# First expert stage in rounds, in one block with the second attention

## The chip, the cores and the metric

One core of a Trainium2 chip runs the whole kernel in a single launch. The metric is the device time in microseconds (us). A core has TensorE (PE; PEld is its weight load), VectorE (DVE), ScalarE (ACT), GpSimd (POOL) and SyncE (SP), which here only issues transfers; sixteen DMA engines serve all queues. SBUF is the on-chip memory, PSUM holds what TensorE writes.

## The reference

Two layers over 16 batches (b = 0 to 15) of L = 512 tokens of width D = 128, T = 8192 tokens in all. Each layer normalises its input and adds an attention and an expert network to it:

```python
xn = _layernorm(x)
x = x + _L0_attn_ref(xn, ...) + _L0_ffn_ref(xn, ...)   # 4 heads, 2 kv heads; 16 experts, 2 per token
xn = _layernorm(x)
x = x + _L1_attn_ref(xn, ...) + _L1_ffn_ref(xn, ...)   # 16 heads of 8, 4 kv heads; 8 experts, 1 per token

# _L0_ffn_ref
w, idx = jax.lax.top_k(softmax(xt @ Wr + br), 2); w = w / sum(w)
h = gelu(xt @ W1[e] + b1[e], approximate=False)        # 128 -> 256
o = h @ W2[e] + b2[e]                                   # 256 -> 128
y = xt + sum over the two chosen e of w * o
```

## The kernel before

It has four stages, each a block of its own with barriers around it, and in a block each engine works through a list of instructions written out by hand, with semaphores between the engines.

- `layer0_attention`: the first attention, batch by batch. It also picks each token's two experts and scatters the normalised rows to a DRAM tensor `xs`, in which each of the E0 = 16 experts has a region of REG = T + 256 rows; a token's slots are expert region plus running count (`slots`, `k.run0`). Slots and weights of a batch go to a DRAM tensor `meta`. SyncE puts zeros behind each region's last row (`zero_tails`). `GroupTable.compute` works out the table of NG0 = 80 groups of GRP = 256 rows in expert order: for each group its first row in `xs` and its expert's weights. Groups beyond the live ones read a spare region.
- `expert_ffn(..., 0, ...)`: the first expert stage. A turn j of TensorE is: transposes of group j + 2 (`rows_of`, L986), up products of group j + 1 (`up`, L998), down products of group j (`down`, L1008). ScalarE applies Gelu (L1029), VectorE copies the transposes out (L1064) and adds the bias (L1086). Eight buffers each for rows, weights and results. SyncE loads rows (L896), ScalarE's queue stores results to `ys` (L1038) and loads weights (L1033). In `ys` the groups lie one after the other, so GpSimd (`move_slots`) rewrites all slots from regions to places in `ys`; then it builds 2 MB of pad rows, and SyncE writes pads and slots to DRAM.
- `layer1_attention`: the second attention. For each batch GpSimd gathers the 8 x 128 result rows from `ys` (L1333), `combine` adds them with their weights to the base, then come statistics (DVE), the rstd chain (`norms`, POOL), normalised rows, transposes, projection (L1855), its copies (ACT, L1519), `rotate`, columns of q and k (L1840), their splits in three bf16 parts (`k_parts`, `q_parts`), and through DRAM the stacks `kex` and `qst` (`k_stack`, `q_stack`, seven transfers each on SyncE). `score_max` (L1828) with `row_max` (L1592) finds each row's maximum ahead of the scores: AHEAD = 8 steps of two. `shift` puts the negated maxima into `qst`. Then the body of a batch has 16 steps: scores (L1798), exponentials (L1496), values (L1811). The body of batch b also holds the preparation of batch b + 2. Batch 0, and most of batch 1, are prepared ahead of the first body; there VectorE does for batch 0 what GpSimd does for the others.
- `expert_ffn(..., 1, ...)`: the second expert stage, 40 groups.

The transposes, projections and columns of the second attention share one PSUM bank `ps_j`, and a variable `free` carries the wait for whoever reads it.

The order ahead of the first body, on TensorE:

```python
free = x_rows((xn_ready, 1), 0, 0)
free = project(free, 0, 0, 0)
...
free = ranks(free, 0, 0)
for m in range(AHEAD):
    for j in range(2):
        score_max(0, 0, 2 * m + j)
...
bodies(pe, body)
```

## Time and profile before

| what | us |
|---|---|
| median of 3 runs | 1650.42 (1649.47 to 1655.25) |
| the profiled execution, its span | 1651.9 |
| first attention | 0 to 346 |
| first expert stage | 346.7 to 508 |
| preparation of the second attention | 508 to 592.9 |
| second attention, 16 bodies | 592.9 to 1444 |
| second expert stage | 1461 to 1642 |

The span is from the first to the last instruction of one profiled execution; here it lies 1.5 us above the median of the runs. TensorE's records cover 1455.9 us (88%) of it, VectorE's 1180.7, ScalarE's 946.4, GpSimd's 833.9.
### The profile page before, as it was taken

The numbers are of one execution on the slowest core, as the hardware profiler recorded it, in microseconds if no ns is written. First come the engines' busy times: TensorE is split into PE (matmuls) and PEld (weight loads), VectorE is DVE, ScalarE is ACT, GpSimd is POOL, SyncE is SP. The second block draws the span as 40 slices with busy tenths as digits, with TensorE's granted clock in tenths as the row PEclk, the third lists the DMA queues.
The fourth block names the chain that finished last, engine by engine and source line by source line (L and its number), as shares of the span: only waits on it lengthen the run. The fifth ranks groups of instructions, "written<-read, shape, count | busy, mean of one in ns | idle before, by whom it ended". The sixth has DMA issues, their size and how long they took to land. (4 is left out here: it accounts for less than half of the span.)

```text
span 1651.9 us, 30013 instructions
## 1 busy us (share of the span) xinstructions
PE 1455.9 (88%) x9488; PEld 716.9 (43%) x9488; DVE 1180.7 (71%) x3123; ACT 946.4 (57%) x1805; POOL 833.9 (50%) x941
## 2 busy tenths in 40 slices
PE   3999999969993279999999999999999999849996
PEld 1444444469993123333333333333333332239996
DVE  3688777833334568899889998899989998514443
ACT  2565556524441147777777778777777777612221
POOL 4688888743003463556555655556565620114443
PEclk9999999979997569999999999999999999969998
DMA  1111211289995111122112221122212210347771
GB/s 38 46 56 54 64 56 49 80 242 298 304 296 145 57 56 46 56 77 73 55 55 65 78 61 54 57 75 73 59 55 62 70 51 13 108 155 239 236 241 58
DMA packets 144965, 165.76 MB, mean 100 GB/s; under 512 B 29073, under 2 KB 115217, under 8 KB 142649
## 3 DMA queue, kind: packets, MB, share of 16 engines
q1 hardware_dynamic: 92377, 74.76, 15.2%
q10 hardware_dynamic: 38608, 58.62, 11.6%
q0 software_dynamic: 13824, 30.47, 6.0%
q8 instruction: 78, 1.28, 0.3%
q14 instruction: 78, 0.64, 0.1%
HBM read 111.93 MB, written 51.30 MB: 99 GB/s over the span
## 5 line engine op out<-in xcount | busy, mean ns | idle before, releaser
L1592 DVE TENSOR_REDUCE c_mx<-c_ps_mx 128x1 f32<-128x512 f32 x1024 | 649.8, 683 | 89.6 <-PE c_ps_mx L1828 82.1
L1496 ACT ACTIVATE c_pt<-c_ps_e 128x512 f32<-128x512 f32 x1024 | 567.1, 601 | 189.9 <-PE c_ps_e L1798 176.3
L1798 PE MATMUL c_ps_e<-c_qst,c_kex 74*128 74x512 bf16 (+1 forms) x1024 | 347.7, 388 | 3.5 <-ACT c_pt L1496 1.9
L1811 PE MATMUL c_ps_v<-c_pt,c_vp 128*32 128x512 f32 x2048 | 274.5, 608 | 1.1 <-ACT c_pt L1496 0.7
L1333 POOL DMA_INDIRECT c_gy<-ys,mt x128 | 124.2, 970 | 276.5 <-PE c_ps_v L1811 129.9
L1828 PE MATMUL c_ps_mx<-c_kex,c_qst 64*128 64x512 bf16 x1024 | 204.6, 396 | 57.9 <-DVE c_mx L1592 40.9
L1828 PEld LDWEIGHTS c_ps_mx<-c_kex,c_qst 64*128 64x128 bf16 x1024 | 49.3, 93 | 367.8 <-DVE c_mx L1592 345.3
L998 PE MATMUL f_ps_h<-f_xT,f_w 128*128 128x256 f32 x800 | 197.0, 386 | 0.2 <-DVE f_xT L1064 0.2
L558 ACT ACTIVATE a_pt<-a_ps_s,temp 128x1024 f32<-128x1024 f32 (+3 forms) x128 | 113.1, 884 | 91.3 <-PE a_ps_s L652 86.3
L499 POOL DMA_INDIRECT xs<-a_xn,a_meta x128 | 135.6, 1059 | 38.1 <-issue 35.3
L998 PEld LDWEIGHTS f_ps_h<-f_xT,f_w 128*128 128x128 f32 x800 | 145.4, 194 | 15.9 <-issue 0.6
L1008 PEld LDWEIGHTS f_ps_y<-f_w,f_h 128*128 128x128 f32 x1120 | 144.0, 192 | 6.3
L1008 PE MATMUL f_ps_y<-f_w,f_h 128*128 128x128 f32 x1120 | 144.3, 275 | 0.0
L1426 POOL DMA_INDIRECT rows<-c_row,c_bsl x64 | 63.8, 997 | 158.3 <-PE c_ps_v L1811 127.0
L951 POOL DMA_INDIRECT out<-f_y,f_x x80 | 76.6, 957 | 116.6 <-DVE f_y L1082 104.1
L1798 PEld LDWEIGHTS c_ps_e<-c_qst,c_kex 74*128 74x128 bf16 (+1 forms) x1024 | 78.5, 97 | 130.5 <-ACT c_pt L1496 76.8
L1029 ACT ACTIVATE f_h<-f_ps_h,f_w 128x256 f32<-128x256 f32 x160 | 68.4, 473 | 90.3 <-PE f_ps_h L998 89.4
L1025 ACT ACTIVATE f_g<-f_ps_h 128x256 f32<-128x256 f32 x120 | 46.1, 384 | 123.2 <-PE f_ps_h L998 104.1
L649 PE MATMUL a_ps_s<-a_qT,a_kT 32*128 32x128 f32 (+3 forms) x512 | 106.8, 494 | 0.3
L1086 DVE TENSOR_TENSOR f_y<-f_ps_y,f_w 128x256 f32<-128x256 f32 x80 | 34.0, 425 | 97.8 <-PE f_ps_y L1008 97.8
L1074 DVE TENSOR_TENSOR f_h<-f_ps_h,f_g 128x256 f32<-128x256 f32 x120 | 50.9, 425 | 67.1 <-ACT f_g L1025 67.1
L1811 PEld LDWEIGHTS c_ps_v<-c_pt,c_vp 128*32 128x32 f32 x2048 | 40.4, 108 | 109.6 <-ACT c_pt L1496 57.4
(225 smaller groups left out, 1895.0 us busy)
## 6 DMA issues: line engine op xcount, KB each, us to landing
f_w<-in_we ACTq DMA_DIRECT2D x80, 321.0 KB, 4.4
f_w<-in_we ACTq DMA_DIRECT2D x37, 576.0 KB, 4.5
c_qst<-qparts SPq DMA_DIRECT2D x75, 192.0 KB
f_x<-rows SPq DMA_DIRECT2D x40, 257.0 KB, 3.9
f_x<-xs SPq DMA_DIRECT2D x80, 128.0 KB, 4.4
ys<-f_y ACTq DMA_DIRECT2D x80, 128.0 KB, 4.3
qparts<-c_qp SPq DMA_DIRECT2D x16, 384.0 KB, 2.5
x<-in_x SPq DMA_DIRECT2D x16, 256.0 KB, 3.0
```

The costliest lines, as they stand in the source:

```text
L499: nc.gpsimd.indirect_dma_start(xs_d, bass.IndirectOffsetOnAxis(ap=meta[:, b % 2, c * NT + t:c * NT + t + 1], axis=0), xn[:, b % RX, t, :], ...
L558: nc.scalar.activation(pt[:, kt % 2, 2 * pr:2 * pr + 2, 0:n], ps_s[:, u % 2, :, 0:n], ACT.Exp, bias=k.temp[:, 3:4], scale=k.temp[:, 1:2]). ...
L649: nc.tensor.matmul(ps_s[:, u % 2, j, 0:L - kt * P], kT[r, b % 2, kt * P:(kt + 1) * P], qT[r, b % 2, kt * P:L], start=True, stop=False)
L951: nc.gpsimd.indirect_dma_start(ys_d, bass.IndirectOffsetOnAxis(ap=x[:, q, t, 2 * D:ROW].bitcast(U32), axis=0), y[:, q, t, :], None).then_i ...
L998: last = nc.tensor.matmul(ps_h[u][:, n, :], w[q][:, col:col + P], xT[:, q % 2, :], start=True, stop=True)
L1008: last = nc.tensor.matmul(ps_y[q % 2][:, t * D:(t + 1) * D], h[:, q % 2, c, t * P:(t + 1) * P], w[q][:, col:col + D], start=c == 0, stop=c ...
L1333: nc.gpsimd.indirect_dma_start(gy[:, p, n, :], None, ys_d, bass.IndirectOffsetOnAxis(ap=mt[:, p, n:n + 1], axis=0)).then_inc(gathered[p], 16)
L1496: nc.scalar.activation(pt[:, s % 4, hl, :], ps_e[:, e_bank(64 * b + n)], ACT.Exp, scale=QSCALE).then_inc(exp_done, 1)
L1592: nc.vector.tensor_reduce(mx[:, g % 2, col:col + 1], ps_mx[:, m_bank(64 * b + 2 * m + par)], AX, ALU.max).then_inc(mx_done, 1)
L1798: nc.tensor.matmul(ps_e[:, e_bank(64 * b + n)], kex[rows, p, k_head(hl), kt * P:(kt + 1) * P], qst[rows, p, q_head(g, hl), :], start=True, ...
L1811: last = nc.tensor.matmul(ps_v[32 * hl:32 * (hl + 1), :], vp[:, p, kt, hl, :], pt[:, s % 4, hl, :], start=kt == 0, stop=kt == NT - 1)
L1828: last = nc.tensor.matmul(ps_mx[:, m_bank(64 * b + 2 * m + par)], qst[rows, p, q_head(g, hl), qt * P:(qt + 1) * P], kex[rows, p, k_head(hl ...
```

## The change

The first expert stage and the second attention become one block, `experts0_and_attention1`.

- The groups are in rounds: group 0 of all 16 experts, then group 1 of all, and so on. `RoundTable` numbers the live ones of 32 x 16 cells by a running sum, a comparison with the partition's number, a reduction and two transposing products on TensorE; places behind the live ones read the spare region.
- Slots and weights stay in SBUF (`k.meta`); the DRAM tensor `meta`, `store_meta` and `move_slots` are gone. VectorE works out the place of every row in `ys` beside groups 4 to 24 (`places`). GpSimd gathers batch 0 when 32 groups are stored, batch 1 when 64 are, batch 2 when all are.
- The expert turns are the same in kind, with two PSUM banks for the up products in place of four and one for the transposes in place of two, borrowed from the attention; `pt` lies over the row and weight buffers. Result stores move from ScalarE's queue to SyncE's.
- `beside(j)` on each engine does a piece of batch 0's preparation behind group j; the first eleven of sixteen `score_max` pairs of tiles stand in turns 69 to 79, with two PSUM banks instead of three. The rest, and batch 1's x rows and projection, follow the loop. Batch 1's k and q columns move into body 0, steps 1 and 2, and its preparation of batch 2 is moved some steps later.
- GpSimd does batch 0's arithmetic and the memsets that VectorE did. Pad rows are an input in DRAM and are copied from there: the spare ones in body 2, the tails as before behind the bodies.

The core of the diff (also changed, not shown: the same moves on the waits of `project`, `x_rows` and the copies in body 0):

```diff
@@ class RoundTable (new)
+    def compute(self, dve):
+        nc.vector.memset(self.ones[:], 1.0)
+        c.link(nc.vector.tensor_scalar(self.row0[:], k.iota[:, 0:E0], float(REG), None, ALU.mult))
+        c.link(nc.vector.tensor_tensor(self.cnt[:], self.run[:], self.row0[:], ALU.subtract))
+        c.link(nc.vector.tensor_tensor(self.live[:].rearrange("p (j e) -> p j e", e=E0), k.cell_lim[:].rearrange("p (j e) -> p j e", e=E0),
+                                       self.cnt[:].unsqueeze(1).to_broadcast(by_cell), ALU.is_lt))
+        c.link(nc.vector.tensor_tensor_scan(self.upto[:], self.ones[:], self.live[:], 0.0, ALU.mult, ALU.add))
+        c.link(nc.vector.scalar_tensor_tensor(self.here[:], self.upto[:], k.place[:, 0:1], self.live[:], ALU.is_equal, ALU.mult))
+        c.link(nc.vector.tensor_tensor(self.at[:], k.cell_at[:], self.here[:].unsqueeze(1).to_broadcast([P, 2, CELLS0]), ALU.mult))
+        nc.vector.tensor_reduce(self.cols[:], self.at[:], AX, ALU.add).then_inc(self.cols_ready, 1)
@@ layer0_attention, TensorE
                     values(b, 0)
+                    if not nxt:
+                        gt.transpose_rows(pe, ps_p)
@@ m_bank
-    return n % RING
+    return n % 2 if n < 2 * PRE else (n - 2 * PRE) % RING
@@ experts0_and_attention1, SyncE
+                def beside(j):
+                    if j == 0:
+                        ...
+                        load(0, 0)
+                        load(0, 1)
+                    ...
+                    if j == 58:
+                        put_k(0, 0)
+                    if j == 60:
+                        put_q(0, 0)
+                    if j == 61:
+                        k_stack(sp, 0, 0)
+                    if j == 62:
+                        q_stack(0, 0)
+                for j in range(NG0):
+                    y_store(j)
+                    if j + NBUF < NG0:
+                        x_load(j + NBUF)
+                    beside(j)
                 shift(0, 0, 0)
@@ SyncE, body
+                    if not prev:
+                        shift(i, o, 1)
+                        put_k(i, o + 1)
+                        put_q(i, o + 1)
+                        k_stack(sp, i, o + 1)
+                        shift(i, o, 2)
+                        q_stack(i, o + 1)
@@ GpSimd
-                gather(0, 0, range(2 * NT))
+                stored(2 * E0)
+                gather(0, 0, range(2 * NT))
+                combine(ln, 0, 0)
                 norms(ln, 0, 0)
+                normal_rows(0, 0)
+                ...
+                stored(4 * E0)
                 gather(0, 1, range(2 * NT))
@@ VectorE
+                for j in range(NG0):
+                    if j + 2 < NG0:
+                        f_rows_of(j + 2)
+                    if j > FIRST:
+                        row_max(0, 0, j - FIRST - 1, (0,))
+                    f_down(j)
+                    beside(j)
                 moments(0, 1)
@@ TensorE
-                    pe.wait_ge(mx_done, 64 * b + 2 * m + 1)
+                    pe.wait_ge(mx_done, 64 * b + 2 * m + (2 if b == 0 and m <= PRE else 1))
+                def beside(free, j):
+                    if j == 49:
+                        free = x_rows(free, 0, 0)
+                    if j in (50, 51):
+                        free = project(free, 0, 0, j - 50)
+                    if j == 55:
+                        free = k_columns(free, 0, 0)
+                    if j == 56:
+                        free = q_columns(free, 0, 0)
+                    if j == 58:
+                        free = ranks(free, 0, 0)
+                    if j >= FIRST:
+                        score_max(0, 0, j - FIRST)
+                    if j == 78:
+                        free = max_columns(free, 0, 0, 0)
+                for j in range(NG0):
+                    if j + 2 < NG0:
+                        f_rows_of(j + 2)
+                    if j + 1 < NG0:
+                        f_up(j + 1)
+                    f_down(j)
+                    free = beside(free, j)
+                for m in range(NG0 - FIRST, PRE):
+                    score_max(0, 0, m)
```

(CH0 = 2, PRE = 16, FIRST = 69.)

## Rows read from the trace of the kernel before

**Rows 1.** The page's strip of the granted clock in 40 equal slices, in tenths.

```profile
PEclk9999999979997569999999999999999999969998
```

**Rows 2.** Windows by stage: length, busy us of each engine (instructions), granted clock, DMA share, GB/s.

```profile
406.00:426.00 20.00, 20.00 (x145) 18.97 (x144) 7.55 (x20) 8.69 (x21) 0.00 (x0) 1.00 1.02 304
499.00:506.00 7.00, 7.00 (x50) 6.61 (x49) 2.69 (x7) 2.73 (x8) 0.00 (x0) 1.00 1.10 354
...
512.00:550.00 38.00, 6.66 (x20) 4.48 (x20) 18.30 (x31) 4.24 (x9) 25.97 (x29) 0.51 0.18 46
550.00:565.00 15.00, 0.36 (x8) 0.30 (x8) 4.97 (x27) 0.00 (x0) 6.23 (x11) 0.50 0.35 104
565.00:592.00 27.00, 15.24 (x49) 5.64 (x49) 21.12 (x34) 3.15 (x7) 4.90 (x6) 0.50 0.07 21
```

**Rows 3.** Timeline of expert turns 77 to 79: start, length, engine, line; idle before in brackets.

```profile
501.43 1.03 PE L998 MATMUL f_ps_h<-f_xT,f_w 128*128 128x256 f32 x4
...
503.40 1.03 PE L998 MATMUL f_ps_h<-f_xT,f_w 128*128 128x256 f32 x4
...
504.08 0.86 ACT L1029 ACTIVATE f_h<-f_ps_h,f_w 128x256 f32<-128x256 f32 x2 [1.12 <-PE f_ps_h L998]
...
504.27 1.05 PE L1008 MATMUL f_ps_y<-f_w,f_h 128*128 128x128 f32 x8
...
505.36 0.42 DVE L1086 TENSOR_TENSOR f_y<-f_ps_y,f_w 128x256 f32<-128x256 f32 x1 [1.22 <-PE f_ps_y L1008]
...
506.02 1.95 PE L1008 MATMUL f_ps_y<-f_w,f_h 128*128 128x128 f32 x16
```

**Rows 4.** Timeline ahead of the first body and in it.

```profile
534.33 1.08 PE L1840 MATMUL c_ps_j<-ident,c_xn 128*128 128x128 f32 x4 [26.36 <-DVE c_xn L1749]
...
568.24 0.61 PE L1828 MATMUL c_ps_mx<-c_kex,c_qst 64*128 64x512 bf16 x2 [0.79 <-DVE c_mx L1592]
...
592.94 0.63 PE L1798 MATMUL c_ps_e<-c_qst,c_kex 74*128 74x512 bf16 x1
...
594.23 1.29 DVE L1592 TENSOR_REDUCE c_mx<-c_ps_mx 128x1 f32<-128x512 f32 x2 [3.06 <-PE c_ps_mx L1828]
...
627.16 0.84 PE L1855 MATMUL c_ps_j<-w,c_xnT 128*128 128x200 f32 x4
```

**Rows 5.** Timeline of GpSimd in the preparation of batch 3.

```profile
656.06 0.95 POOL L1333 DMA_INDIRECT c_gy<-ys,mt  x1 [0.30 <-issue]
...
659.40 1.90 POOL L1344 TENSOR_TENSOR c_gy<-c_gy,mt 128x1024 f32<-128x1024 f32 x1 [2.38 <-DMA c_gy<-ys,mt]
...
663.95 0.28 POOL L1381 COPY c_vp<-c_prj 128x128 f32<-128x128 f32 x1
...
668.37 0.24 POOL L1356 TENSOR_SCALAR c_tmp<-c_mv 128x4 f32<-128x4 f32 x1 [3.57 <-DVE c_mv L1688]
...
671.85 3.14 POOL L1408 TENSOR_SCALAR c_xn<-c_x,c_mv,c_rstd 128x128 f32<-128x128 f32 x4
```

**Rows 6.** Timeline of SyncE at the end of the first attention.

```profile
341.24 3.88 SPq L307 DMA_DIRECT2D f_x<-xs  x4
```

**Rows 7.** SyncE's issues by line: number, ns least/median/most.

```profile
L1235 SPq DMA_DIRECT2D c_kex<-kparts x64: 635/665/697, 552.3 to 1343.5; - x64
...
L896 SPq DMA_DIRECT2D f_x<-xs x76: 377/378/707, 347.5 to 494.1; - x76
```

**Rows 8.** Timeline of ScalarE: x copies of batches 2 and 3, one body apart.

```profile
625.29 0.60 ACT L1508 ACTIVATE c_xnT<-c_ps_j 128x512 f32<-128x512 f32 x1 [0.36 <-PE c_ps_j L1840]
...
678.12 0.60 ACT L1508 ACTIVATE c_xnT<-c_ps_j 128x512 f32<-128x512 f32 x1 [0.36 <-PE c_ps_j L1840]
```

**Rows 9.** Windows in the first attention and at the second one's end.

```profile
192.00:198.90 6.90, 5.55 (x30) 2.03 (x26) 6.21 (x9) 5.10 (x6) 6.38 (x4) 1.00 0.08 26
200.00:208.00 8.00, 8.00 (x63) 4.00 (x62) 5.79 (x32) 3.31 (x7) 6.32 (x8) 0.86 0.24 76
...
1440.00:1442.00 2.00, 0.81 (x6) 0.42 (x4) 0.55 (x2) 0.39 (x1) 0.00 (x0) 1.00 0.37 152
```

More of the change, by code:

```diff
@@ L1134, in layer1_attention @@
         sb, ps, sem = allocators(nc, ctx)
-        xb, mt, base_in, meta_in = k.xb, k.mt, k.base_in, k.meta_in
+        xb, base_in = k.xb, k.base_in
+        slot, cell, expert, turn, within = (sb(f"c_{n}", [P, NB, 2 * NT]) for n in ("slot", "cell", "expert", "turn", "within"))
+        upto = sb("c_upto", [P, 2, NB, 2 * NT])
+        rows0 = sb("c_rows0", [P, NB, 2 * NT], U32)
+        place_steps, placed = sem("c_place_steps"), sem("c_placed")
         gy = sb("c_gy", [P, 2, 2 * NT, D])
@@ L1461, in body, with stored @@
                         gather(i, o + 3, (5, 6, 7), 15)
-                gather(0, 0, range(2 * NT))
+                    if not prev:
+                        q_parts(pc, i, o + 2)
+                def stored(upto):
+                    for q in range(NBUF):
+                        pool.wait_ge(f_y_out[q], 16 * (upto // NBUF))
+                nc.gpsimd.memset(ones2[:], 1.0).then_inc(made, 1)
+                nc.gpsimd.memset(kex[0:P // 2, :, KV1 // 2:KV1, :], 0.0).then_inc(made, 1)
+                nc.gpsimd.memset(qst[0:P // 2, :, H1 // 2:H1, :], 0.0).then_inc(made, 1)
+                nc.gpsimd.memset(rcp[:], 0.0).then_inc(exp_done, 2)
+                nc.gpsimd.memset(mx[:], 0.0).then_inc(mx_done, 2)
                 nc.gpsimd.memset(qk[:], 0.0).then_inc(pv, 2)
@@ L1476, in _ @@
                 normal_rows(0, 1)
-                pool.wait_ge(const_in, 48)
                 rotate(0, 1)
-                gather(0, 2, range(2 * NT))
+                stored(NG0)
+                gather(0, 2, range(0, NT))
                 k_parts(pc, 0, 1)
                 q_parts(pc, 0, 1)
+                gather(0, 2, range(NT, 2 * NT))
                 bodies(pool, body)
@@ L1589, in row_max @@
                     dve.wait_ge(mx_ps, 32 * b + m + 1)
-                    for par in range(2):
+                    if b == 0 and m == 0:
+                        dve.wait_ge(mx_done, 2)
+                    for par in halves:
                         col = 8 * par + m % 8
@@ L1745, in _ @@
-                statistics(0, 0)
-                moments(0, 0)
-                dve.wait_ge(rstd_ready, 1)
-                for t in range(NT):
-                    last = nc.vector.tensor_scalar(xn[:, 0, t, :], x1[:, 0, t, :], mv[:, t, 0:1], rstd[:, t:t + 1],
-                                                   ALU.subtract, ALU.mult)
-                last.then_inc(xn_ready, 1)
-                keep_x1(0, 0)
-                dve.wait_ge(const_in, 48)
-                dve.wait_ge(pv, 2)
-                dve.wait_ge(prj_sb, NT)
@@ new lines, in beside @@
+                def beside(j):
+                    places(j - 4)
+                    if j == 45:
+                        statistics(0, 0)
+                    if j == 46:
+                        moments(0, 0)
+                        keep_x1(0, 0)
+                    if j == 53:
+                        choose(0, 0)
+                    if j == 54:
+                        choose_index(0, 0)
+                    if j == 55:
+                        one_hot(0, 0)
+                    if j == 59:
+                        slots(0, 0)
+                    if j > FIRST:
+                        row_max(0, 0, j - FIRST - 1, (1,))
+                    if j == 79:
+                        shifts(0, 0, 0)
+                    if j == 79:
+                        statistics(0, 1)
@@ L1955, in body @@
                         if s == 13 and nxt2:
+                            free = q_columns(free, i, o + 2) if prev else k_columns(free, i, o + 2)
+                        if s == 15 and not prev:
                             free = q_columns(free, i, o + 2)
@@ new lines, in f_up @@
+                def f_up(j):
+                    q = j % NBUF
+                    pe.wait_ge(f_w_in[q], 16 * (j // NBUF + 1))
+                    pe.wait_ge(f_xT_sb, j + 1)
+                    for c in range(CH0):
+                        if j >= 1:
+                            pe.wait_ge(f_h_sb, CH0 * j + c - 1)
+                        nc.tensor.matmul(ps_fh[c][:, 0:GRP], f_w[q][:, c * P:(c + 1) * P], fxT[:, q % 2, :],
+                                         start=True, stop=True).then_inc(f_h_ps, 1)
@@ new lines, in f_down @@
+                def f_down(j):
+                    q = j % NBUF
+                    pe.wait_ge(f_h_sb, CH0 * (j + 1))
+                    if j >= 2:
+                        pe.wait_ge(f_y_sb, j - 1)
+                    for t in range(GT):
+                        for c in range(CH0):
+                            col = F0 + c * D
+                            last = nc.tensor.matmul(ps_fy[j % 2][:, t * D:(t + 1) * D], fh[:, q % 2, c, t * P:(t + 1) * P],
+                                                    f_w[q][:, col:col + D], start=c == 0, stop=c == CH0 - 1)
+                    last.then_inc(f_y_ps, 1)
```

593 lines of the change are left out of this document (310 added, 283 removed).

## The prediction

> **What bounds the kernel now.** I read the page's clock strip first, then the windows by stage, then timelines of the first expert stage, of the stretch behind it and of two batches of the second attention. The strip [rows 1] (40 slices of 41.3 us) falls to 7, 5 and 6 tenths in slices 13 to 15, right behind the first expert stage. The windows [rows 2] say what lies there. At 406 to 426 us TensorE is busy all the time at the full granted clock, and the DMA engines move 304 GB/s. From 512 to 592 us TensorE is busy 6.66 + 0.36 + 15.24 us of 80, at 0.5. This is the preparation of batch 0 of the second attention, a chain through GpSimd, VectorE, ScalarE, DMA and TensorE with nothing beside it. The last matmul of the expert stage ends at 506.02 + 1.95 = 507.97 us [rows 3], the first scores start at 592.94 [rows 4]: 84.97 us, the prize. GpSimd, which begins the chain, has nothing to do at 406 to 426 [rows 2]. So the chain could run earlier, if its input existed. Today it doesn't: groups are in expert order, so batch 0's rows are complete only with the last group.
>
> **What the change does to this.** In rounds, batch 0 can only point into the first 32 of the 80 cells (at most 512 of its rows go to one expert, two groups), batch 1 into the first 64. GpSimd may gather batch 0 when cell 31 is stored. One TensorE turn (a group's two transposes, up and down products) is 1.03 us of up products, 1.05 of down products and the transposes, which overlap; one comes every 1.97 us (503.40 less 501.43) [rows 3]. Counted back from 507.97, turn 31 ends near 413 us, and I give the store 4 to land. Eight gathers at 1.25 us (0.95 and 0.30 between), 2.4 us of landing and the three combining operations (4.6 us, 659.40 to 663.95) [rows 5] give x1 near 434 us; VectorE takes its statistics in turn 45, near 441. The preparation fits, and GpSimd has the time.
>
> **The stage gets longer.** Five terms stand between the 80 turns and the first scores:
> - Products beside the groups, now at the full clock: x transposes, q and k columns at 0.6 each (half of 1.08, rounded up), two projections at 0.84, eleven pairs of maximum products at 0.39 (0.61 at half speed), ranks and one transpose 0.5 [rows 4]: 1.8 + 1.7 + 4.3 + 0.5 = 8.3 us. I charge all of it, since TensorE sets the stage's pace.
> - Waits on helpers: TensorE stands before two projections and the q columns until ScalarE, which first does the next group's two Gelus and a weight issue, has copied the bank: about 0.8 us each. The x rows (turn 49, near 449 us) come after the moments (turn 46, 443 and 0.4 us), the rstd chain (668.37 to 671.85, 3.5 us) and the normalisation of 3.14 us [rows 5]: 450 to 451, about 2 us late. VectorE's batch work behind the add adds 1. Together 5.5, between 0 (all arrives in time) and 9.
> - SyncE's queue: an x load takes 0.97 us (3.88 for four) [rows 6], a store is taken like a load's bare issue, 0.38 [rows 7], 1.35 of 1.97 us per turn, so it keeps up. But in turns 61 and 62 it issues the seven k and the seven q copies, each up to 0.665 us [rows 7]: 4.3 + 4.6 us. The x load of group 71 stands behind them and leaves some 12.5 us after the end of turn 61, lands 4 later, and is wanted after 13.6. TensorE waits about 3 to 5 us in turn 69: 4, between 0 and 8.
> - Maxima inside turns 70 to 79: there are two banks, so the pair of turn j waits for both reductions of the pair before it, and the second of these stands on VectorE behind the group's add. TensorE waits 0.42 (the add, [rows 3]) + 0.65 (half of 1.29) + two handovers, 1.2 us, ten times: 12 us. The bounds are 8 (the 0.79 of today's ping-pong, ten times) [rows 4] and 18 (add and both reductions).
> - Behind the loop. The moments of batch 1 stand there: VectorE is 2 us late with them, rstd 3.5, normalisation 3.14, transposes 0.6, ScalarE 0.6, projection 0.84, copies 0.75, projection 0.84, with handovers 12.5 us. The five remaining pairs at 1.8 us (0.39 + 1.29 + handovers) fit beside. Between 9 and 15.
>
> Sum 8.3 + 5.5 + 4 + 12 + 12.5 = 42.3 us in place of 84.97: 42.7 saved.
>
> **Body 0.** The regular batch takes 52.83 us (678.12 less 625.29) [rows 8], 3.30 per step. The x copy at 625.29 stands in the eighth step, behind seven steps and the first exponential, 24 us into a regular body; body 0 needed 32.35, so it lost 8.4 already. In the new one batch 1's k and q columns are made in steps 1 and 2 (1.2 us more), GpSimd's splits follow at 15 us, the k copies, the shift and the q copies take SyncE until 27, and the first maximum of batch 1 is due at 26.5: 3 us of waiting with the landing. Batch 2's x rows in step 11 cost 1, and a start at half clock some 4.5 (9 us of it). 9.7 instead of 8.4: 1.3 us lost, between 4 gained and 8 lost. Later batches: one copy of slots less on SyncE, no bound.
>
> **The other edits.** The end of the first attention is set by SyncE: behind the sixteen tails its x loads leave from 341.24 [rows 6]. It stays. The new table has 512-wide VectorE operations, fewer than the 1280-wide ones; TensorE stops for it behind the first values of batch 15, 2 to 3 us, and the weight loads leave that much later, still ahead of the x loads. The slots' arithmetic moves to VectorE, two small operations a turn for 16 turns, under 0.6 us beside 0.84 of 1.97. Memsets go to idle GpSimd. The up products have two PSUM banks in place of four: between a bank's last product and the next into it lie at least the down products (1.05 us), in which the two Gelus (0.86) empty it [rows 3]. The 2 MB of pads move into batch 2, where the queue has some 13 us until its next shift; all at nothing, and 2 to 5 us if that cover fails.
>
> Profiled span 1651.9 - 42.7 + 1.3 = 1610.5; the median of the runs, 1650.42, lies 1.5 below the span. **1609 us.**
>
> **Transfers.** The prologue's own transfers are 0.18 x 38 + 0.35 x 15 + 0.07 x 27 = 14.0 us of all engines [rows 2], and they now meet a stage with share 1.02. If that is full, the stage grows by up to 14, less what TensorE's own waits give: my sum has room, since it stretches the stage by about 29 us. The ceiling is not at 1.02: from 499 to 506 us the share was 1.10 at 354 GB/s [rows 2]. I take nothing on top. The Trainium skill's page DMA: Bandwidth & Descriptors, section Where 436 GB/s comes from, puts the memory's limit per core near 358 GB/s. By it 54 GB/s are free over the 37 turns from 32 to 68, 3.9 MB as an estimate, enough for the added transfers; by the share as a full one the sum would be up to 14 us more.
>
> **The rivals.**
> - DMA decides in the stage (share 1.02 speaks for it, 1.10 at 354 GB/s against): up to 14 more, 1623. Chance 0.13.
> - Batch 0's rows come late in a crowded stage, or one of the waits doubles: 8 more, 1617. 0.10.
> - The helpers are all in time: the waits and the queue term vanish, 9.5 less, and body 0 gives 2.5 more: 1597. 0.10.
> - The clock falls in turns 70 to 79, where TensorE stands 1.2 of 3.6 us. It was below 1 in the stretch from 200 us, behind 6.9 us of 32-row products with 5.55 busy [rows 9], which speaks for it; against, it held at 1.00 from 1440 to 1442 with 0.81 busy of 2, and most products of these turns are of full width. Half clock costs 1.97 + 0.2 a turn: 21 more, 1630. 0.07. The Trainium skill's TensorE: Matmul & The Clock Gate, A second HAM failure mode: psum-queue depth-cycling, says that small idles between groups of products at each change of banks let the clock swing; by that rule this is what would happen here.
> - Slower: neighbouring groups now want different experts' weights. Had the same 321 KB been cheap to read again and again, turns would become transfer-bound. It outweighs the 41 us when a turn takes 41/80 = 0.5 us more, 2.48 us, 235 instead of 304 GB/s; at 2.6 us the time is 1660. Nothing in the trace shows that repeats are cheaper. 0.05.
> - It doesn't do what it says: one wait holds the preparation back to the stage's end, so that only the cleared boundary and the memsets are saved, 5 us or so: no change to tell. 0.03.
>
> **How the numbers follow.** The likeliest, 0.52, is 1609, between 1599 and 1620 with the bounds of its terms taken by root of squares. The range takes in the early helpers and the DMA rival, and stops before the clock: 1594 to 1627. Runs agree within some 0.3%, so 0.5% (8 us) is what can be told from no change. Faster 0.91, same 0.03, slower 0.06.
>
> **What the profile after would show.** Gathers of batch 0 near 420 us and of batch 1 near 500; a first scores product near 550; in turns 70 to 79 one pair of maximum products each 3.6 us, with TensorE's wait ending in c_mx; an idle before f_ps_x in turn 69 ended by a DMA; granted clock 1.0 to the stage's end; the first maximum of batch 1 ended by a DMA. Turns longer than 2 us before turn 49 would show the transfers as the cause, half-speed products in the last ten the clock.

## The result and the profile after

The changed kernel takes 1643.93 us (median of 4 runs, 1642.65 to 1644.49), the kernel before, run beside it, 1650.82: a ratio of 0.9951, interval 0.9936 to 0.9965, 8 us faster by the ratio and 7 by the medians. The prediction was 1609, with 1594 to 1627 as the range: the sign was right, and four fifths of the gain did not come.

The profiled execution has a span of 1642.1 us, 9.8 less than before. Where do the other 31.6 us of the expected 41.4 (42.7 in the stage less 1.3 in body 0) lie? First the strip of the granted clock, which answers to [rows 1], and windows: one to set beside [rows 2], then a few in the stretch in which TensorE stands.

```profile
PEclk9999999879998889999999999999999999969998
```

```profile
406.00:426.00 20.00, 20.00 (x145) 18.98 (x144) 8.01 (x23) 8.51 (x21) 0.00 (x0) 1.00 0.99 306
504.00:506.00 2.00, 0.09 (x1) 0.00 (x0) 0.42 (x1) 0.00 (x0) 0.00 (x0) 1.00 0.73 192
506.00:508.00 2.00, 0.00 (x0) 0.00 (x0) 0.00 (x0) 0.00 (x0) 0.00 (x0) 0.63 1.11 226
508.00:510.00 2.00, 0.00 (x0) 0.00 (x0) 0.00 (x0) 0.00 (x0) 0.00 (x0) 0.50 0.65 164
...
512.00:514.00 2.00, 0.00 (x0) 0.00 (x0) 0.00 (x0) 0.00 (x0) 0.00 (x0) 0.50 0.28 103
```

Slices 13 to 15 of the strip read 8, 8, 8 where they read 7, 5, 6: less time at the half level, not none; and slices 8 and 9, in the first attention, read 8 and 7 where 9 and 7 stood. The middle of the stage is as before: 145 products in 20 us, full clock, 306 GB/s. But at 504 us TensorE stops for 13 us, and its clock is at the half level (0.50) in the windows from 508 on. The DMA engines move 103 to 226 GB/s meanwhile, well under the 306 of the turns. TensorE's timeline of the changed kernel, from turn 49 to the preparation of batch 2 in body 0:

```profile
457.60 0.63 PE L1965 MATMUL c_ps_j<-ident,c_xn 128*128 128x128 f32 x4 [1.68 <-POOL c_xn L1452]
...
461.21 0.92 PE L1980 MATMUL c_ps_j<-w,c_xnT 128*128 128x200 f32 x4 [1.00 <-ACT c_xnT L1571]
...
501.89 0.44 PE L2092 MATMUL c_ps_mx<-ident,pt 128*128 128x128 f32 x2 [1.22 <-DMA pt<-xs]
...
517.20 0.69 PE L2092 MATMUL c_ps_mx<-ident,pt 128*128 128x128 f32 x2 [13.12 <-DMA pt<-xs]
...
524.39 0.39 PE L1953 MATMUL c_ps_mx<-c_kex,c_qst 64*128 64x512 bf16 x2 [1.12 <-DVE c_mx L1692]
...
528.03 0.39 PE L1953 MATMUL c_ps_mx<-c_kex,c_qst 64*128 64x512 bf16 x2 [1.12 <-DVE c_mx L1692]
...
553.77 1.06 PE L2113 MATMUL c_ps_v<-pt,f_h 128*128 128x128 f32 x8
...
560.80 0.61 PE L1953 MATMUL c_ps_mx<-c_kex,c_qst 64*128 64x512 bf16 x2 [1.39 <-DVE c_mx L1692]
...
569.59 0.38 PE L1927 MATMUL c_ps_e<-c_qst,c_kex 74*128 74x512 bf16 x1
...
605.67 0.61 PE L1953 MATMUL c_ps_mx<-c_kex,c_qst 64*128 64x512 bf16 x2 [10.24 <-DMA c_qst<-qparts]
...
621.69 1.09 PE L1965 MATMUL c_ps_j<-ident,c_xn 128*128 128x128 f32 x4 [4.14 <-POOL c_xn L1452]
```

The two long waits end with transfers: 13.12 us for a group's rows in turn 69 (`pt<-xs`; the row buffers lie in `pt`), 10.24 us for the q stack of batch 1 in body 0. SyncE's timeline shows what was in its queue just ahead of each:

```profile
497.62 1.44 SPq L1265 DMA_DIRECT2D c_qst<-qparts  x2
499.10 0.74 SPq L1269 DMA_DIRECT2D c_qst<-qparts  x1
499.88 1.39 SPq L1265 DMA_DIRECT2D c_qst<-qparts  x2
501.32 0.63 SPq L1269 DMA_DIRECT2D c_qst<-qparts  x1
501.99 0.43 SPq L1271 DMA_DIRECT2D c_qst<-qparts  x1
502.47 0.37 SPq L1322 DMA_DIRECT2D ys<-f_y  x1
503.83 0.39 SPq L1318 DMA_DIRECT2D pt<-xs  x1
...
591.47 1.36 SPq L1265 DMA_DIRECT2D c_qst<-qparts  x2
...
595.71 0.43 SPq L1271 DMA_DIRECT2D c_qst<-qparts  x1
```

The rows of group 71 are asked for at 503.83, at the moment TensorE wants them, so they are late by a landing; but that landing takes 13 us, not the 4 of the sum. It isn't alone. Two weight loads that ScalarE's queue carries, with no stack copy in front of them, were issued in the same stretch (at 500.49 and 503.91). Their landings, and that of the row load, in the listing of the issues (the last number is us from issue to landing; the median of the whole run is 4.5 for the weights, 4.7 for the rows):

```profile
pt<-in_we ACTq DMA_DIRECT2D x1, 321.0 KB, 11.0
...
pt<-in_we ACTq DMA_DIRECT2D x1, 321.0 KB, 10.5
pt<-xs SPq DMA_DIRECT2D x1, 128.0 KB, 13.3
```

So the delay is not confined to the queue that holds the stack. SyncE's issues stall too: the result store issued at 505.92 took 4.54 us to issue and the row load after it 2.25, where 0.4 to 0.5 are usual. In body 0 the seven copies are issued from 591.47 to 596.14 and have landed at 605.67, 14.2 us after the first. The two waits have one suspect: the q stack, 1180 KB.

Last, ScalarE's x copy of batch 3, which answers to the second of [rows 8]:

```profile
668.32 0.60 ACT L1571 ACTIVATE c_xnT<-c_ps_j 128x512 f32<-128x512 f32 x1 [0.36 <-PE c_ps_j L1965]
```

It is 9.8 us ahead of 678.12, exactly the difference of the spans: from body 1 on nothing is lost or won, and the whole account lies ahead of it.

| step | predicted | measured |
|---|---|---|
| start of the stage | as before | 349.78 for 346.71: 3.1 later |
| waits on helpers (1.68 + 1.00 + 1.14 + 1.44) | 5.5 | 5.3 |
| turns 68 and 69, rows late (1.22 + 13.12, and 1.6 at half clock) | 4 | 15.9 |
| maxima inside turns, nine waits of 1.12 | 12 | 10.1 |
| from the last product to the first scores (554.83 to 569.59), a tenth such wait among it | 12.5 | 14.8 |
| products beside the groups (measured: by difference) | 8.3 | 12.5 |
| in place of 84.97 | 42.3 | 58.6 |
| body 0 | 1.3 | 13.5 |

58.6 is (569.59 - 349.78) less the 161.26 of the old stage (507.97 - 346.71); 13.5 is 23.35, by which the scores start earlier, less 9.8. Misses: 3.1 + 16.3 + 12.2 = 31.6 us.

### The profile page after: what moved, and what is told of

The parts are those of the page before. It is cut to its first block and busy times, and to the rows that moved or that the text cites. A ratio compares the mean times of both kernels' runs of the same rounds, so it can differ in the third digit from the quotient of the medians.

```text
span 1642.1 us, 29856 instructions
## 1 busy us (share of the span) xinstructions
PE 1455.0 (89%) x9492; PEld 720.0 (44%) x9492; DVE 1173.7 (71%) x3136; ACT 944.5 (58%) x1805; POOL 833.3 (51%) x926
## 5 line engine op out<-in xcount | busy, mean ns | idle before, releaser
L1559 ACT ACTIVATE pt<-c_ps_e 128x512 f32<-128x512 f32 x1024 | 567.0, 601 | 198.8 <-PE c_ps_e L1927 187.3
L1940 PE MATMUL c_ps_v<-pt,c_vp 128*32 128x512 f32 x2048 | 274.5, 608 | 1.1 <-ACT pt L1559 0.7
L1377 POOL DMA_INDIRECT c_gy<-ys,c_rows x128 | 123.9, 968 | 224.2 <-PE c_ps_v L1940 108.4
L500 POOL DMA_INDIRECT xs<-a_xn,meta x128 | 136.1, 1063 | 37.4 <-issue 34.6
L1646 ACT ACTIVATE f_h<-c_ps_e,pt 128x256 f32<-128x256 f32 x160 | 67.4, 470 | 123.2 <-PE c_ps_e L2102 123.2
L990 POOL DMA_INDIRECT out<-f_y,f_x x80 | 76.6, 957 | 115.4 <-DVE f_y L1087 102.9
L1017 PE MATMUL f_ps_h<-f_xT,f_w 128*128 128x256 f32 x480 | 112.8, 386 | 0.0
L1017 PEld LDWEIGHTS f_ps_h<-f_xT,f_w 128*128 128x128 f32 x480 | 90.0, 194 | 10.9
L2102 PE MATMUL c_ps_e<-f_xT,pt 128*128 128x256 f32 x320 | 85.8, 392 | 0.7 <-ACT f_h L1646 0.7
L493 POOL TENSOR_TENSOR a_fac<-a_ftmp,mhalf 128x24 f32<-128x24 f32 x16 | 67.1, 4193 | 21.4 <-DVE a_ftmp L353 21.2
L1027 PEld LDWEIGHTS f_ps_y<-f_w,f_h 128*128 128x128 f32 x480 | 59.7, 192 | 2.0
```

The source lines that it names most:

```text
L500: nc.gpsimd.indirect_dma_start(xs_d, bass.IndirectOffsetOnAxis(ap=k.meta[:, b, c * NT + t:c * NT + t + 1], axis=0), xn[:, b % RX, t, :], N ...
L1017: last = nc.tensor.matmul(ps_h[u][:, n, :], w[q][:, col:col + P], xT[:, q % 2, :], start=True, stop=True)
L1027: last = nc.tensor.matmul(ps_y[q % 2][:, t * D:(t + 1) * D], h[:, q % 2, c, t * P:(t + 1) * P], w[q][:, col:col + D], start=c == 0, stop=c ...
L1377: nc.gpsimd.indirect_dma_start(gy[:, p, n, :], None, ys_d[0:min(NG0, 2 * E0 * (b + 1)) * GRP, :], bass.IndirectOffsetOnAxis(ap=rows0[:, b, ...
L1559: nc.scalar.activation(pt[:, s % 4, hl, :], ps_e[:, e_bank(64 * b + n)], ACT.Exp, scale=QSCALE).then_inc(exp_done, 1)
L1940: last = nc.tensor.matmul(ps_v[32 * hl:32 * (hl + 1), :], vp[:, p, kt, hl, :], pt[:, s % 4, hl, :], start=kt == 0, stop=kt == NT - 1)
```

## The experiments

The theory at first: the copies of the stack use few of the sixteen DMA engines, so they land late and hold up what is behind them. The rivals: the memory's bandwidth, SyncE's issue time, the order in its queue.

**thirds: the last third's copies in the other order.**

```diff
-                                             part.unsqueeze(0).to_broadcast([whole, DH1, n])).then_inc(landed, 16)
+                                             part.unsqueeze(1).to_broadcast([DH1, whole, n])).then_inc(landed, 16)
```

> Edit: in both stacks the copies of the last third are ordered with the eight columns outermost and the two or three repeats inside, as the other copies already are (they had the repeats outermost). The same bytes, the same number of copies. Theory (the copies run on few DMA engines, so they land late and hold up what is queued behind them): the wait in turn 69, 13.1 us, falls by about 4 and the wait for the first maximum of batch 1 in body 0, 10.2 us, by 3 to 4; the time falls by 6 to 9 us, to about 1636. Rival, the memory's bandwidth: the same bytes, no change. Rival, SyncE's issue time: seven issues as before, no change.

**spread: five copies, two of them with sixteen source rows.**

```diff
-                        for a in range(3):
-                            ...
-                            if a < 2:
-                                sp.dma_start(qst[row:row + PART, ...], part.unsqueeze(1).to_broadcast([DH1, 3, n]))
+                        sp.dma_start(qst[base:base + 2 * PART, ...], both.unsqueeze(1).to_broadcast([2 * DH1, 3, n]))
```

> Edit: as the run with the thirds, and the copies of the first two parts of q, two for each half, become one of 48 rows whose source has 16 outermost rows: five copies in place of seven, the same bytes. Theory (few engines): the stack lands within some 5 us of its last issue; the wait in turn 69 falls from 13.1 to about 4, that in body 0 from 10.2 to about 3, and with the stretches at half clock behind them the time falls by 14 to 18 us, to about 1628. Rival, issue time: two issues of 0.7 us fewer, 1.4 us in each place, 1641. Rival, bandwidth: no change, 1644.

Measured: 0.9922 (0.9901 to 0.9942) and 0.9925 (0.9899 to 0.9950), 4 to 5 us less than the change each by the ratios, with intervals that overlap its own, where 6 to 9 and 14 to 18 were expected: no gain that can be told. In the two traces the stage is 0.4 and 1.0 us shorter than in the change's (the table at the end of this section). The profiled run called thirds is 4.5 us shorter in all, because its stage began 5.3 us earlier, which the copies can't have done. Both traces show the same two waits, little shorter (turn 69 and body 0 of the first run, then turns 68 and 69 and body 0 of the second):

```profile
510.29 0.69 PE L2091 MATMUL c_ps_mx<-ident,pt 128*128 128x128 f32 x2 [11.54 <-DMA pt<-xs]
...
601.11 0.61 PE L1952 MATMUL c_ps_mx<-c_kex,c_qst 64*128 64x512 bf16 x2 [9.25 <-DMA c_qst<-qparts]
```

```profile
504.30 0.44 PE L2092 MATMUL c_ps_mx<-ident,pt 128*128 128x128 f32 x2 [2.62 <-DMA pt<-xs]
...
516.47 0.69 PE L2092 MATMUL c_ps_mx<-ident,pt 128*128 128x128 f32 x2 [9.98 <-DMA pt<-xs]
...
606.19 0.61 PE L1953 MATMUL c_ps_mx<-c_kex,c_qst 64*128 64x512 bf16 x2 [8.01 <-DMA c_qst<-qparts]
```

With the copies spread over more engines, the windows of the spread run show a full share at a low rate:

```profile
508.00:510.00 2.00, 0.00 (x0) 0.00 (x0) 0.00 (x0) 0.00 (x0) 0.00 (x0) 1.00 1.05 202
510.00:512.00 2.00, 0.00 (x0) 0.00 (x0) 0.00 (x0) 0.00 (x0) 0.00 (x0) 0.58 1.08 231
512.00:514.00 2.00, 0.00 (x0) 0.00 (x0) 0.00 (x0) 0.00 (x0) 0.00 (x0) 0.50 1.09 207
```

So few engines are not the whole of it: at a full share the mixture of stack and loads still moves only 202 to 231 GB/s, against 306 for the loads alone.

**bench: the transfers by themselves**, one after the other behind the second attention, with the other engines idle; one execution.

```diff
+                    go(to_q(0, 24), from_q(0, 8).unsqueeze(1).to_broadcast([8, 3, 4096]))
+                    wait(1)
+                    go(to_q(0, 24), from_q(0, 8).unsqueeze(0).to_broadcast([3, 8, 4096]))
+                    ...
+                    go(ptt[0:128, 0:2048], from_y(128, 16, 2048))
+                    wait(1)
+                    go(ptt[0:64, 0:4096], from_y(64, 32, 4096))
+                    ...
+                    go(ptt[0:48, 0:2048], from_y(48, 16, 2048))
+                    go(ptt[64:112, 0:2048], from_y(48, 16, 2048))
+                    wait(2)
```

> Edit: behind the second attention SyncE issues eleven kinds of transfer one at a time, each waited for, into dead buffers: the copy of 24 rows in both orders (196 KB), the one of 48 rows (393 KB), plain loads into 24, 48, 128 and 64 partitions (196, 393, 1049 and 1049 KB), 48 rows with each source row read three times at a pitch of 16 KB and of 16.5 KB, two loads of 48 partitions, one in either half, together, and then the whole q stack in the three ways of the runs before; all but the stacks twice. The results are those of the changed kernel. Theory as it stands now (the cost of the stack is the rate at which rows of few partitions can be written): the spread stack was 200 GB/s at a DMA share of 1.05 in the changed stage. Then 1049 KB into 64 partitions take nearly twice what they take into 128, the two halves together take little more than one, pitch and repeats change nothing, and the whole stack takes 11 to 13 us in the first way and 8 to 10 in the third. Rival (few engines): 24 rows in the order with three repeats outermost take twice what they take in the other, the 48 rows hardly more than the 24, and 64 partitions are no slower than 128. Rival (the source: repeats or pitch): 48 plain rows are much faster than 48 with repeats, or 16.5 KB faster than 16 KB. The Trainium skill's page SBUF — State Buffer, section Door 1: The DMA port swizzle, says that partitions 0 to 63 reach half of the ports, no more than 0 to 31; by it the first of these would be seen.

The windows of its second round, each laid around one transfer (to a quarter of a microsecond), in the order of the expectation:

```profile
1481.75:1483.25 1.50, 0.00 (x0) 0.00 (x0) 0.00 (x0) 0.00 (x0) 0.00 (x0) 0.50 0.47 131
1485.50:1488.75 3.25, 0.00 (x0) 0.00 (x0) 0.00 (x0) 0.00 (x0) 0.00 (x0) 0.50 0.19 60
1490.50:1492.25 1.75, 0.00 (x0) 0.00 (x0) 0.00 (x0) 0.00 (x0) 0.00 (x0) 0.50 1.04 225
1494.75:1496.00 1.25, 0.00 (x0) 0.00 (x0) 0.00 (x0) 0.00 (x0) 0.00 (x0) 0.50 0.61 157
1497.75:1500.00 2.25, 0.00 (x0) 0.00 (x0) 0.00 (x0) 0.00 (x0) 0.00 (x0) 0.50 0.88 175
1502.50:1505.75 3.25, 0.00 (x0) 0.00 (x0) 0.00 (x0) 0.00 (x0) 0.00 (x0) 0.50 0.85 323
1507.50:1512.00 4.50, 0.00 (x0) 0.00 (x0) 0.00 (x0) 0.00 (x0) 0.00 (x0) 0.50 1.08 233
1515.25:1517.00 1.75, 0.00 (x0) 0.00 (x0) 0.00 (x0) 0.00 (x0) 0.00 (x0) 0.50 1.04 225
1520.00:1522.25 2.25, 0.00 (x0) 0.00 (x0) 0.00 (x0) 0.00 (x0) 0.00 (x0) 0.50 0.89 175
1524.50:1528.75 4.25, 0.00 (x0) 0.00 (x0) 0.00 (x0) 0.00 (x0) 0.00 (x0) 0.50 0.97 185
1531.50:1542.50 11.00, 0.00 (x0) 0.00 (x0) 0.00 (x0) 0.00 (x0) 0.00 (x0) 0.50 0.34 107
1544.50:1554.00 9.50, 0.00 (x0) 0.00 (x0) 0.00 (x0) 0.00 (x0) 0.00 (x0) 0.50 0.47 125
1556.25:1563.50 7.25, 0.00 (x0) 0.00 (x0) 0.00 (x0) 0.00 (x0) 0.00 (x0) 0.50 0.81 163
```

Two effects can be told apart. **The order of the repeats** (first two lines): the same 24 rows take 1.5 us with the columns outermost and 3.25 with the three repeats outermost, at a share of 0.47 and 0.19, some 7.5 and 3 engines of 16. **The partitions reached** (lines 6, 7, 10): 1049 KB into 128 partitions move at 323 GB/s, into 64 at 233, and two loads of 48 partitions, one in either half, take 4.25 us together and 2.25 alone, as if they followed each other. Both were issued by SyncE; whether two queues change this was not tested. Repeats at the source and a pitch of 16 KB make nothing slower: 393 KB take 1.75 us with them (lines 3 and 8), 2.25 plain and at 16.5 KB (lines 5 and 9). The whole stack takes 11.0 us in its first form, 9.5 and 7.25 in the other two; at the rate of 128 partitions it would be 3.7. Of the expectations, 64 partitions take 1.4 times what 128 do and not nearly twice, the two halves together take nearly twice what one does and not little more, and the third form of the stack is faster than the 8 to 10 us. So the first theory was half of it.

Both effects are in the Trainium skill. Its page DMA: Bandwidth & Descriptors, section Why a DMA increments its semaphore by 16 and not by 1, says that a copy uses the largest number of engines up to 16 that divides the outermost dimension of both sides: 8 for the first order, 3 for the second, and the shares of 0.47 and 0.19 agree. The Trainium skill's SBUF — State Buffer, section Door 1: The DMA port swizzle, says that partitions 0 to 63 reach half of the ports; the 233 against 323 GB/s agree in direction, though the rate is 0.72 of the other and not half. The same page, section "Can I just issue two DMAs to hit both halves?", says that two transfers to the two halves don't add up; the 4.25 us agree.

**xring: row loads on ScalarE's queue.**

```diff
-                    if j + NBUF < NG0:
-                        x_load(j + NBUF)
@@ f_weights, behind the weight load
+                    act.dma_start(f_x[:, j % NBUF], xs_d[bass.ds(row, GRP), :]...).then_inc(f_x_in[j % NBUF], 16)
```

> Edit: the row loads of groups 8 to 79 are issued by ScalarE behind its weight loads, a turn later than SyncE issued them, so that they stand behind no stack copy in a queue. Theory (few engines busy for some 10 us): a row load needs all its engines, so it still waits where the copies sit, but no longer behind their issue: the wait in turn 69 falls to 3 to 6 us, the time by 5 to 9. Rival, order in SyncE's queue is all of it: the wait disappears, 13 us less, 1631. Rival, bandwidth: no change. Cost for all: one more issue of 0.4 us per turn on ScalarE, which is busy 0.86 of 1.97; at nothing, unless it comes in front of a Gelu.

Measured: 1.0102 (1.0085 to 1.0120), 25 us slower than the change: the bound that was put at nothing. ScalarE's second issue now stands between Gelus, TensorE waits for `f_h` by 0.15 to 0.54 us in turn after turn, and a turn takes 2.6 us (221 products in the 40 us from 380, twice 145 in [rows 2]). For the landing it still tells something. TensorE now waits in turn 68, for a row load that ScalarE issued at 525.48, between SyncE's copies of the q stack and with none in front of it in its own queue:

```profile
540.51 0.69 PE L2092 MATMUL c_ps_mx<-ident,pt 128*128 128x128 f32 x2 [7.22 <-DMA pt<-xs]
```

```profile
pt<-xs ACTq DMA_DIRECT2D x1, 128.0 KB, 15.0
```

The load lands 15.0 us after its issue, no sooner than the 13.3 of the change; the two row loads issued before it took 3.8 and 5.0. The wait is shorter (7.22 for 13.12) because the load left 7.8 us before TensorE wanted it, and not at that moment. So another queue does away with the delay of the issue and not with that of the landing: all that is issued beside the stack is late, whatever its queue. Theory and rival both expected less time and got more; the rival that the order in SyncE's queue is all of it fails on the landing as well.

**behind: fifteen of the sixteen pairs of maxima behind the loop.**

```diff
-FIRST = 69
+FIRST = 79
@@ TensorE, behind the loop
                     score_max(0, 0, m)
+                    if m == 8:
+                        free = max_columns(free, 0, 0, 0)
```

> Edit: fifteen of the sixteen pairs of maximum products and the first column transpose stand behind the loop; only the pair of turn 79 is left in it. Turns 69 to 78 fall back to 1.98 us each, 10 x 1.65 = 16.5 us less, and ten more pairs follow behind the loop at 2.0 us, 20 us. The x rows and projection of batch 1 still stand between the last pairs. Theory (the pairs inside turns are worth little): 3 to 5 us slower, 1648. Rival, the wait of 1.12 us in each turn is a loss that the order could avoid: faster by 5 or more. The wait in turn 69 stays at 13 in both.

Measured: 0.9942 (0.9925 to 0.9959), no difference to the change that could be told, neither the loss of 3 to 5 us nor a gain. In the traces a pair inside a turn costs 1.65 us (3.63 less 1.98) and one behind the loop 1.99, ten of each differ by 3.4. In the profiled execution the stage is 1.8 us longer than the change's, with the waits in turns 68 and 69 together 1.0 shorter, and body 0 is 4.3 longer: its first 5 us are at a clock of 0.50, the change's at 1.00. What hides this in the time is a stage that began 3.5 us earlier. The wait in turn 69 stays (12.0 us).

**lateq and lateq_spread: also the q stack in turn 72 in place of 62**, with the stack in seven and in five copies.

```diff
-                    if j == 62:
+                    if j == 72:
                         q_stack(0, 0)
```

> Edit: as the run with the pairs behind the loop, and the q stack of batch 0 is issued in turn 72, behind the last row load, in place of turn 62. The stack then holds up no row load and has turns 72 to 79 to land. Theory (the 13 us of turn 69 are the row loads behind the stack): against the run with the pairs behind the loop the wait goes and the clock stays at full, 13 to 16 us less, ratio to the kernel before about 0.985, 1629. Rival (the row loads are late for the k stack, the stores or the loads themselves): a wait of 5 us or more stays in turn 69. Rival (the loss moves on): the first pair waits for the stack in turn 79 and little is won, 1640.

> Edit: the same with the stack in five copies, the 48-row ones among them. Theory (landing bound by the rate into few partitions): 2 us less in body 0, as 8.0 against 10.2 us of waiting in the trace of the spread run; no other change, ratio 0.984. Rival (the all-engine copy harms what runs beside it): slower than the run before by 2 us or more, through the result stores of turns 73 to 79.

Measured: 0.9888 (0.9870 to 0.9906) and 0.9886 (0.9872 to 0.9901). Against the run with the pairs behind the loop that is 9 us less, for 13 to 16 expected; the wait in turn 69 is gone (the row loads land in 4.6 to 5.6 us), and the window from 505 to 520 us has the full clock at a DMA share of 0.86 in the first run and 1.06 in the second. It is the q stack that held up the row loads. But the stack still lands late, and in lateq part of the loss moves on, as its second rival had it: the first pair of maxima stands 4.71 us, and the profile names nothing that ended the wait.

```profile
524.86 0.61 PE L1953 MATMUL c_ps_mx<-c_kex,c_qst 64*128 64x512 bf16 x2 [4.71 <-issue]
```

Of what that pair waits for, the stack is what was issued last (from 509.82 to 514.63), so its landing is the likely cause: 15 us after the first copy. With five copies this idle time is 0.21 us. In body 0 the waits are 10.54 and 8.00 us. The two traces differ by 4.2 us in the stage and 4.6 in body 0; the two ratios don't show it.

**qfirst: in body 0 the q stack ahead of the shift, the k stack behind it.**

```diff
                         put_q(i, o + 1)
-                        k_stack(sp, i, o + 1)
-                        shift(i, o, 2)
                         q_stack(i, o + 1)
+                        shift(i, o, 2)
+                        k_stack(sp, i, o + 1)
```

> Edit: the changed kernel with the q stack of batch 1 ahead of the second shift of body 0 and the k stack behind it. Theory: q's last copy is issued at about 589 us in place of 596.1, the k stack ends at 596; the first maximum waits for k then, until 599 to 601 in place of 605.7, and the scores of step 8 wait for the shift by 2 to 3 us: 3 to 6 us less than the changed kernel, ratio 0.992. Rival (the landing is slow for all that SyncE has in its queue, in whatever order): no change, 0.995.

Measured: 0.9918 (0.9904 to 0.9932), as expected. The wait for the stack is replaced by one for the shift, which now stands behind it in the queue:

```profile
601.41 0.61 PE L1927 MATMUL c_ps_e<-c_qst,c_kex 74*128 74x512 bf16 x1 [6.19 <-DMA c_qst<-c_shb]
```

6.19 in place of 10.24 us. By the ratios this is 5 us less than the change, in the trace body 0 is 3.1 us shorter.

**three, best and best_table: three PSUM banks for the maxima, then also qfirst, then also the table's products later.**

```diff
-    return n % 2 if n < 2 * PRE else (n - 2 * PRE) % RING
+    return n % RING
@@ first attention, TensorE, only in best_table
                     values(b, 0)
-                    if not nxt:
-                        gt.transpose_rows(pe, ps_p)
...
                     scores(b, 6)
+                    if not nxt:
+                        gt.transpose_rows(pe, ps_p)
```

> Edit: the run with the late stack in five copies, and the maximum products use three PSUM banks in turn again (with the pairs behind the loop the third bank is no longer needed for the groups' transposes). Theory (behind the loop a pair takes 1.99 us because two banks make TensorE wait for both reductions of the pair before; with three it takes 0.61 + 0.79 = 1.4 us as in [rows 4]): fifteen pairs, 9 us less, ratio 0.983. Rival (the pairs are bound by VectorE's two reductions and what stands between them): 1.9 us each, no change, 0.9886. Rival (batch 1's x rows and projections, 12 to 15 us behind the loop, become the end): half of it, 0.986.

> Edit: the same, and in body 0 the q stack ahead of the second shift and the k stack behind it, as in the run that showed 0.9918 against 0.9951. Theory: it adds 3 to 5 us to the run with three banks, ratio 0.980. Rival (with the stack in five copies the wait in body 0 was 8.0 us, and the scores' wait for the shift takes its place): no more than 1 us, 0.983.

> Edit: the same, and the two transposing products of the round table stand behind the seventh scores of batch 15 in the first attention in place of behind its first values; VectorE places the rows behind the base addition. Theory (the 2.5 us for which TensorE stood before these products are part of the attention's end, 340.0 + 2.0 in the trace of the thirds run against 336.9 + 2.1 in that of the kernel before): 2 to 3 us less than the run before it, ratio 0.9785. Rival (the end is set by SyncE's tails and row loads, as the prediction had it): no change or, as the table is later, 1 us more.

Measured: 0.9820 (0.9804 to 0.9836), 0.9792 (0.9774 to 0.9810) and 0.9816 (0.9801 to 0.9830). The pairs with three banks, from the run called three:

```profile
525.60 0.61 PE L1953 MATMUL c_ps_mx<-c_kex,c_qst 64*128 64x512 bf16 x2 [0.79 <-DVE c_mx L1692]
527.00 0.61 PE L1953 MATMUL c_ps_mx<-c_kex,c_qst 64*128 64x512 bf16 x2 [0.79 <-DVE c_mx L1692]
```

1.40 us each for 1.99: by the ratios 11 us less than lateq_spread, for 9 expected; in the traces 7.7 less from the loop's last product to the first scores. The order in body 0 adds 4.6 by the ratios, whose intervals overlap slightly, and 2.4 in body 0 of the traces. The later table gives nothing, 4 us more if anything, which was the rival's case: the last output of the first attention comes earlier (336.66 for 343.08 us in the trace of best), but the table, and with it the row loads, comes later (341.44 for 339.13), and the stage begins at 346.81 for 347.37. The best version takes 1618.62 us (median of 5, 1615.53 to 1622.70), 34 us less than the kernel before and, by the ratios, 26 less than the change, with the same work in another order.

The stretches in the traces, one execution each, in us ("stage" is from its first product to the first scores, "body 0" from there to the x copy of batch 3):

| run | stage begins | stage | body 0 |
|---|---|---|---|
| before | 346.71 | 246.2 | 85.2 |
| change | 349.78 | 219.8 | 98.7 |
| thirds | 344.44 | 219.4 | 101.3 |
| spread | 351.25 | 218.8 | 98.5 |
| behind | 346.28 | 221.6 | 103.0 |
| lateq | 345.69 | 211.7 | 102.9 |
| lateq_spread | 348.85 | 207.5 | 98.2 |
| qfirst | 350.46 | 219.1 | 95.6 |
| three | 345.08 | 201.2 | 98.1 |
| best | 347.37 | 201.6 | 95.7 |
| best_table | 346.81 | 201.1 | 97.0 |

From the change to best the code is the same up to the stage's beginning, and yet that moves by 7 us. A difference of a few us in the time of one pair of runs is therefore to be trusted only where the stretches show it too.

## Why the prediction was wrong

- **What bounds the kernel, and the prize**: right. The chain ran beside the groups; the stage's middle kept its pace, so neither the DMA rival as a stretching of every turn nor the dearer weights showed. Of the signs named for the profile after, two failed: the clock did not stay at 1.0 to the stage's end, and the first scores came at 569.59 and not near 550.
- **Waits on helpers** (5.5, measured 5.3) **and maxima inside turns** (12, measured 10.1, and the tenth behind the loop; each ended by `c_mx`, at a clock of 1.00 from 530 to 545 us): right. The clock rival did not happen there. The pairs were costed well but not weighed: the two banks that let them into the turns made the five behind the loop dear as well, and moving them out with three banks won 11 us.
- **SyncE's queue, "TensorE waits about 3 to 5 us in turn 69"**: the first step that failed. It counted the issue of the fourteen copies, which was right, and then let the row load land in 4 us as if the engines were free. The stack takes 11.0 us alone, and the load behind it came 13.3 us after its issue: 15.9 us of waiting and half clock where 4 stood. lateq shows that the stack is the cause: issued behind the last row load it leaves no wait in turn 69, 9 us won. Order in the queue is at most a small part of it: loads on ScalarE's queue were late as well (10.5 and 11.0 us in the change, 15.0 in xring). What it is in the engines (few of them in use, few partitions written) was shown for the stack alone, in bench, and not for a mixture.
- **Body 0, "3 us of waiting with the landing"**: the second, and the same error. The landing was taken from ordinary transfers; measured are 10.24 us, and qfirst (5 us won by order alone) shows that it was the copies. That is 7.2 of the 12.2. Batch 2's x rows cost 4.14 us where 1 was charged, and 4.14 to 4.16 in thirds, spread, lateq and qfirst alike, whatever the stack did: a term of its own that was too small; TensorE waits there for GpSimd's rows. The last 1.9 are by difference, and they hide more: the 4.5 us for a start at half clock did not come in this trace (the clock was 1.00 from the first scores to 590), so 6.4 us are without a charge. A part is the clock behind the two waits, 0.82 from 606 to 622 us; the rest was not followed up. In behind the start was at half clock, and body 0 took 4.3 us more with nearly the same wait (10.43 us), so the charge had the right size for the case that it was made for.
- **"It stays", the end of the first attention**: in the profiled execution 3.1 us late. The table is not the likely cause: the granted clock was 0.57 and 0.58 from 308 to 316 us there. In the change, spread and qfirst it was 0.83 from 300 to 320, and the stage began at 349.78 to 351.25; in thirds, behind, lateq, three and best, with the same table, it was 1.00 over these 20 us, and the stage began at 344.44 to 347.37, around the 346.71 of before. TensorE did stand 2.5 us before the table's products, but that is not what decides. In the change SyncE does, as predicted: its row loads leave at 344.41 for 341.24, and the first product follows 5.4 us behind them (5.5 before). In the five traces with the full clock they leave at 337.54 to 339.17, and the first product follows the last output product by 2.2 to 2.7 us: there TensorE decides. So the step "It stays" failed by the row loads' 3.2 us. Why the clock falls in some of these executions is open.
- **Behind the loop**, 14.8 for 12.5, inside its bounds. **Products beside the groups**, 12.5 by difference for 8.3: a pair adds 0.53 us to a turn beside its wait (3.63 - 1.98 - 1.12), not 0.39; the rest was not followed up.

The price of the stack stood in the trace of before. There seven copies of half the size leave from 556.51 on, and the first maximum, which needs them, comes 8.9 us later, with TensorE idle:

```profile
556.51 1.34 SPq L1252 DMA_DIRECT2D c_qst<-qparts  x2
...
565.45 0.61 PE L1828 MATMUL c_ps_mx<-c_kex,c_qst 64*128 64x512 bf16 x2 [11.86 <-issue]
```

The engines moved 104 GB/s from 550 to 565 us [rows 2]. At this rate the 1180 KB would take 11.3 us, an estimate that the 11.0 of bench bears out. The prediction read the same stretch as 0.35 x 15 = 5.3 us of all engines, with room for them in the stage.

## What to carry to other kernels

A transfer has two prices, its issue and its landing, and what is in flight beside it pays the second, on other queues too. Don't take a common landing for an odd shape: look at the outermost dimension on both sides and at how many partitions it writes, and divide its bytes by the GB/s of a window in which it ran alone. Work that is moved into a stage which already uses the DMA engines fully belongs behind the last load that the stage waits for, not merely where its input is ready.

## What was not expected of the hardware

- The same 196 KB took 1.5 or 3.25 us by the order of two loops in the source's pattern.
- 1049 KB into 64 partitions: 4.5 us, into 128: 3.25; and two copies from one queue, one into either half of the partitions, took as long as one after the other (4.25 us for two, 2.25 for one).
- A row load on a queue without stack copies landed 15.0 us after its issue while the stack was written, 3.8 to 5.0 before.
- The granted clock fell to 0.57 in the first attention in some traces and stayed at 1.00 in others, in a stretch with TensorE busy 3.85 to 4.00 of each 4 us.
